# Forward transform of a sample run inside the convolution loop of the next sample, third convolution with one PSUM bank

**Profiler page.** One profiled execution on the slowest core, in us unless ns is written; L12 is line 12 of the kernel. 1 busy time (PEld: TensorE's weight loads), 2 busy tenths in 40 slices (PEclk: granted clock), 3 DMA queues, 4 the chain that ended last, 5 costly groups with the idle time before them and its releaser, 6 DMA issues. The chain is left out here.

```text
span 4658.3 us, 121171 instructions
## 1 busy us (share of the span) xinstructions
PE 4319.9 (93%) x40114; PEld 2689.2 (58%) x40114; DVE 2766.9 (59%) x4426; ACT 3312.9 (71%) x6225; POOL 1800.2 (39%) x2099
## 2 busy tenths in 40 slices
PE   4999999999999999999999999999678877999998
PEld 2545554454545555554454545445477777888887
DVE  4555555555555555555555555555589975565555
ACT  3878888787878878788787888778578876333333
POOL 4465564555555555554545556455300000000000
PEclk9999999999999999999999999999899999999999
DMA  5877777786778777777786777778799978999999
GB/s 143 199 175 180 186 195 174 174 197 170 184 182 193 178 179 185 184 188 181 176 199 167 187 186 189 172 174 196 242 367 342 340 277 347 390 404 400 394 401 381
DMA packets 676835, 1092.21 MB, mean 234 GB/s; under 512 B 117520, under 2 KB 548400, under 8 KB 616560
## 3 DMA queue, kind: packets, MB, share of 16 engines
q1 hardware_dynamic: 675952, 1090.82, 81.4%
q10 hardware_dynamic: 768, 0.26, 0.0%
HBM read 763.44 MB, written 327.43 MB: 234 GB/s over the span
## 5 line engine op out<-in xcount | busy, mean ns | idle before, releaser
L370 PE MATMUL bank<-ring_B,w_now 128*64 128x512 f16 (+1 forms) x14283 | 3112.1, 379 | 93.2 <-DVE w_now L580 47.0
L370 PE MATMUL bank<-ring_A,w_now 128*64 128x512 f16 (+1 forms) x14283 | 3112.2, 379 | 0.0
L370 PEld LDWEIGHTS bank<-ring_B,w_now 128*64 128x64 f16 x14283 | 1557.3, 110 | 1531.8 <-issue 55.9
L370 PEld LDWEIGHTS bank<-ring_A,w_now 128*64 128x64 f16 x14283 | 1558.5, 110 | 41.3
L593 DVE SCALAR_TENSOR_TENSOR ring_A<-bank,ring_A 128x512 f16<-128x512 f32 (+1 forms) x1027 | 697.7, 679 | 1193.3 <-ACT ring_A L438 1160.9
L308 ACT COPY ring_B<-ring_A 64x516 f32<-64x516 f32 x1590 | 988.2, 621 | 533.8 <-DVE ring_A L593 421.6
L310 ACT COPY ring_B<-ring_A 64x516 f32<-64x516 f32 x1059 | 658.5, 622 | 12.3
L438 ACT ACTIVATE ring_A<-bank 128x512 f16<-128x512 f32 (+1 forms) x1027 | 600.6, 585 | 48.3 <-PE bank L370 30.4
L743 POOL TENSOR_TENSOR ring_A<-xn,ring_A 128x512 f16<-128x512 f32 x515 | 581.5, 1129 | 94.6 <-POOL xn L741 93.8
L1414 PE MATMUL i_ob<-i_back,i_u 128*128 128x256 f32 x2048 | 530.3, 381 | 13.8 <-ACT i_u L1440 11.0
L1469 DVE SCALAR_TENSOR_TENSOR i_ot<-i_ob,i_bias_bc,i_xt 128x512 f32<-128x512 f32 x512 | 362.8, 747 | 299.4 <-DMA i_xt<-x 204.3
(11 more groups left out here) (160 smaller groups left out, 4470.7 us busy)
## 6 DMA issues: line engine op xcount, KB each, us to landing
f_xt<-x SPq DMA_DIRECT2D x128, 1024.0 KB, 7.3
i_xt<-x SPq DMA_DIRECT2D x128, 1024.0 KB, 16.5
out<-i_ot SPq DMA_DIRECT2D x128, 1024.0 KB, 14.1
st_in_A<-in_x SPq DMA_DIRECT2D x65, 1024.0 KB, 7.4
st_in_B<-in_x SPq DMA_DIRECT2D x65, 1024.0 KB, 7.7
x_in_A<-in_x SPq DMA_DIRECT2D x324, 192.0 KB, 3.9
res_A<-in_x SPq DMA_DIRECT2D x324, 192.0 KB, 5.1
res_B<-in_x SPq DMA_DIRECT2D x324, 192.0 KB, 5.0
```

Source lines behind the costliest of these rows:

```text
L370: last = nc.tensor.matmul(dst[64 * half:64 * half + 64, 0:nb * IMG], w_now[n][:, w, 64 * dx:64 * dx + 64], r[side][:, kind, s0:s0 + nb, dx ...
```

**Starting point.**

| what | us |
|---|---|
| median of 3 runs | 4654.07 (4653.11 to 4660.08) |
| span of the profiled execution | 4658.3 |
| PE busy | 4319.9 (93%) |
| ACT busy | 3312.9 (71%) |
| DVE busy | 2766.9 (59%) |
| POOL busy | 1800.2 (39%) |

**Reference program.**

```python
# layer 0: group norm, then three 3x3 convolutions whose weights are mixed per sample
gap = x.mean(axis=(2, 3)); h = relu(gap @ w_c1.T)
coeff = softmax((h @ w_c2.T).reshape(B, 32, 4) / 30, axis=2)
w1, w2, w3 = (einsum('boe,eoc->boc', coeff, w) for w in (weight1, weight2, weight3))
x = x + conv(conv(conv(gn(x), w1), w2), w3)
# layer 1: group norm, then a Hartley transform of which 64 x 64 modes are kept and mixed
X = dht2d(gn(x)); Xr = flip_periodic(X)                  # dht2d: fft2, real - imag
even, odd = (Xc + Xrc) / 2, (Xc - Xrc) / 2               # the 64 x 64 cuts
total = einsum('bixy,ioxy->boxy', even, weight) + einsum('bixy,ioxy->boxy', odd, flip_periodic(weight))
x = x + dht2d(pad(total), is_inverse=True) + bias
```

**Patch.**

`build_forward` is gone. The convolution stage runs sample 0 alone; from sample 1 on, the loop over a sample also transforms the sample before it: SP reads groups of its image (`load_image`) through two buffers, GpSimd makes the high part (`image_hi`), VectorE the low part (`image_lo`), TensorE's work comes behind the third convolution of every third step, VectorE and ScalarE evict it. Sample 15 is transformed behind the loop, with the high part on ScalarE. The scales of layer 1 are computed per sample at its start. The modes are stored per sample. To free a PSUM bank, the third convolution has one bank and waits for its own eviction. The mix stage loads all its weights itself.

```diff
-        bank = [[ps(f"bank{n}{i}", [P, 512]) for i in range(2)] for n in range(3)]
+        bank = [[ps(f"bank{n}{i}", [P, 512]) for i in range(2)] for n in range(2)]
+        bank.append([ps("bank20", [P, 512])] * 2)
+        small_ps = ps("small_ps", [P, 512])
+        f_b = [prep_ps, prep_ps2]
@@ sync
+            def load_image(f, n0, g):
+                sp.wait_ge(f_lo, n0 * 2 + (2 * g + 1))
+                sp.dma_start(f_xt[g % 2], xv[f, :, 4 * g:4 * g + 4, :]).then_inc(f_here[g % 2], 16)
+            def store_modes(f, n0, g):
+                sp.wait_ge(f_got, n0 + (g + 2))
+                sp.dma_start(f_d[:, :, 4 * g:4 * g + 4, :, f, :]...., f_s[g % 2]....).then_inc(f_out[g % 2], 16)
...
+                for i in range(4):
+                    for g, buf in ((2 * i + 1, "A"), (2 * i + 2, "B")):
+                        if forward and i < 3:
+                            load_image(f, fn, g + 1)
                         sp.wait_ge(x1_ready, n0 + (3 * g + 1) + 1)
                         store_out(buf, s, 6 * g - 4)
                         sp.wait_ge(lo_ready[0], n0 + (3 * g + 3) + 1)
+                        load_x(buf, s, 6 * (g + 2), 6 if g < 8 else 4)
                         load_res(buf, s, 6 * (g + 2) - 4)
...
+                        if forward and i:
+                            store_modes(f, fn, g - 3)
@@ tensor
-                pe.wait_ge(emptied, (count if first else count - 1) + 1)
+                pe.wait_ge(emptied, (count if first or n == 2 else count - 1) + 1)
...
+            def transforms(fn, i):
+                over_w(-2, fn + i * 2)
+                over_h(-1, fn + i * 2)
+            def transforms_later(fn, i):
+                over_w(-1, fn + i * 2)
+                over_h(0, fn + i * 2)
...
+                        for t in range(3, 9):
+                            step(ni, t, {3: (None, None, lambda: transforms(fi, 0)), 6: (None, None, lambda: transforms_later(fi, 0))
+                                         }.get(t, (None, None, None)))
@@ scalar
+                            if t == 4:
+                                take_modes(-2, fi, out_before)
+                            if t == 7:
+                                take_modes(-1, fi, out_before)
                             step(ni, t)
@@ vector: between the low parts of the second and the third ring
+                        extras = {5: lambda: image_lo(g, 0, fn), 6: lambda: image_lo(g, 1, fn), 7: lambda: take_y(g, fn, f),
+                                  8: lambda: image_lo(g + 1, 0, fn)}
+                        if i:
+                            extras |= {3: lambda: image_lo(g - 1, 1, fn), 4: lambda: take_y(g - 1, fn, f)}
@@ gpsimd
+            def image_hi(g, j, n):
+                if j == 0:
+                    pool.wait_ge(f_here[g % 2], n * 8 + (8 * (g - g % 2) + 16))
+                    pool.wait_ge(f_yps, n + (g + 1))
+                part = lambda t: t[:, 2 * j:2 * j + 2, :].rearrange("p c w -> p (c w)")
+                ch = 4 * g + 2 * j
+                nc.gpsimd.tensor_scalar(part(f_xh[g % 2]), part(f_xt[g % 2]), f_norm[:, ch:ch + 1], None, ALU.mult).then_inc(f_hi, 1)
@@ build_mix
-                    for t in range(T):
-                        load_weights(sp, turned_d, k, t, wt[k % 2], w_here[k % 2])
+                for t in range(T):
+                    load_weights(sp, turned_d, k, t, wt[k % 2], w_here[k % 2])
@@ build
-            build_forward(nc, x1, x1_stats, spec, modes, middle, turned, wt, S)
```

More of the change, by code:

```diff
@@ L72, in build_convs @@
         cst = sb("cst", [P, NCONST])
-        same_group, to_group, to_channel, ident = (cst[:, i * P:(i + 1) * P] for i in range(4))
+        same_group, to_group, to_channel, ident, groupq = (cst[:, i * P:(i + 1) * P] for i in range(5))
         mask = lambda i: cst[:, 5 * P + i:5 * P + i + 1]
@@ L224, in load_first @@
                     load_stat(buf, s2, g - 1)
[L226 to L250, removed]
@@ new lines, in store_middle, with x1_in_dram, sample @@
+            def store_middle(f):
+                sp.wait_ge(mid_got, f + 2)
+                sp.dma_start(fm_d[f], f_mid).then_inc(mid_out, 16)
+            def x1_in_dram(s):
+                for k, n in (("C", 1), ("A", 5), ("B", 5), ("D", 1)):
+                    sp.wait_ge(stored[k], s * (64 * n) + 1)
+            def sample(s, half, forward):
+                snap = (lambda v: v) if isinstance(s, int) else sp.snap
+                nxt = snap((s + 1) % S)
+                n0 = snap(s * NCH)
+                sp.wait_ge(turned, s * 8 + 1)
+                for j in range(ROWS):
+                    y = snap((s * -ROWS + (3 * M // 2 - j)) % (M // 2) + M // 2) if half else s * ROWS + j
+                    sp.dma_start(w_rows[j * C:(j + 1) * C, :, 0:M], mode_w[:, :, bass.ds(y, 1), :].rearrange("i o a x -> i o (a x)")
+                                 ).then_inc(rows_here, 16)
+                if forward:
+                    f, fn = snap(s - 1), snap(s * 8 - 8)
+                    x1_in_dram(s)
+                    load_image(f, fn, 0)
+                    load_image(f, fn, 1)
+                for i in range(4):
+                    for g, buf in ((2 * i + 1, "A"), (2 * i + 2, "B")):
+                        if forward and i < 3:
+                            load_image(f, fn, g + 1)
@@ L274, in _ @@
[L274 to L286, removed]
+                nxt2 = snap((s + 2) % S)
+                sp.wait_ge(stat_read, s * 8 + 8)
+                sp.sem_inc(passed, 1)
+                for g, buf, done in ((1, "A", 9), (2, "B", 10)):
+                    sp.wait_ge(x1_ready, n0 + (3 * done + 1) + 1)
+                    store_out(buf, s, 6 * done - 4)
+                    load_x(buf, nxt, 6 * g, 6)
+                    load_res(buf, nxt, 6 * g - 4)
+                    load_stat(buf, nxt2, g - 1)
+                    if forward:
+                        store_modes(f, fn, 5 + g)
@@ new lines, in sample @@
+                sp.wait_ge(turned, s * 8 + 9)
+                r0 = snap(s * ROWS - half * (M // 2)) if half else s * ROWS
+                for i, at in ((0, half), (1, 1 - half)):
+                    for j in range(ROWS):
+                        sp.dma_start(turned_d[bass.ds(r0 + j, 1), i, at].rearrange("a i x -> (a i) x"),
+                                     w_cols[i][j * C:(j + 1) * C].rearrange("p x o -> p (x o)")).then_inc(turned_out, 16)
+                sp.wait_ge(x1_ready, n0 + NCH + 1)
@@ new lines, in sample @@
+                for q in range(Q):
+                    b, n = edge(q)[1]
+                    sp.dma_start(shifted(x1s, s, q, 62 + b, n), out["D"][q * C:(q + 1) * C, b:b + n, :]).then_inc(stored["D"], 16)
+                if forward:
+                    store_middle(f)
+            sp.wait_ge(res_zeroed, 1)
+            load_first(0, 1 % S)
+            sp.wait_ge(first_done, 1)
+            sp.dma_start(f_cst, spec[:, 0:OFF_BACK]).then_inc(spec_here, 16)
+            sp.dma_start(f_pick[:], spec[:, OFF_PICK:OFF_PICK + C]).then_inc(spec_here, 16)
@@ L288, in _ @@
+            sample(0, 0, False)
+            for half, a, b in ((0, 1, S // 2), (1, S // 2, S)):
+                with sp.Fori(a, b) as s:
+                    sample(s, half, True)
+            f, fn = S - 1, 8 * (S - 1)
+            x1_in_dram(S)
+            for g in range(3):
+                load_image(f, fn, g)
+            for g in range(8):
+                if g < 5:
+                    load_image(f, fn, g + 3)
+                store_modes(f, fn, g)
+            store_middle(f)
             for k, n in (("C", 1), ("A", 5), ("B", 5), ("D", 1)):
-                sp.wait_ge(stored[k], 64 * n * S + 1)
@@ L294, in _ @@
                     sp.wait_ge(st_here[k], 16 * (4 * S + 1))
-            sp.wait_ge(stored_stats, 16)
             sp.wait_ge(turned_out, 128 * S + 1)
+            for i in range(2):
+                sp.wait_ge(f_out[i], 64 * S + 1)
+            sp.wait_ge(mid_out, 16 * S + 1)
         def taps_view(m, n, dx):
@@ L374, in conv, with over_h, over_w, middle @@
                 last.then_inc(conv_done[n], 1)
+            def over_h(g, n):
+                pe.wait_ge(f_lo, n * 2 + (2 * g + 5))
+                pe.wait_ge(f_yok, n + (g + 1))
+                for wc in range(2):
+                    for c in range(4):
+                        dst = f_b[wc][:, c * NH:(c + 1) * NH]
+                        for a in range(2):
+                            cols = slice(a * IMG + wc * P, a * IMG + (wc + 1) * P)
+                            nc.tensor.matmul(dst, f_xh[g % 2][:, c, cols], f_wave[:, 0, a], start=(a == 0), stop=False)
+                            nc.tensor.matmul(dst, f_xh[g % 2][:, c, cols], f_wave[:, 1, a], start=False, stop=False)
+                            last = nc.tensor.matmul(dst, f_xl[g % 2][:, c, cols], f_wave[:, 0, a], start=False, stop=(a == 1))
+                last.then_inc(f_yps, 1)
+            def over_w(g, n):
+                pe.wait_ge(f_yok, n + (g + 2))
```

(277 more changed lines are left out.)

435 lines of the change are left out of this document (98 added, 337 removed).

**Estimate beforehand.** TensorE was taken to bound the convolution stage, but not the forward stage. The terms 4654 - 455 + 332 + 60 + 12 gave 4603 us; with 25 us allowed for new waits the forecast was 4628 us, range 4585 to 4700.

**After the run.** New time over old: 1.0802, so slower.

| kernel | median us | range | ratio to before, 95% interval |
|---|---|---|---|
| before, same chip | 4654.27 | 4653.11 to 4660.08 | |
| changed | 5027.01 | 5019.0 to 5035.43 | 1.0802 [1.0783, 1.082] |

The change makes the kernel 373 us slower. The forecast was 4628 us.

The account below looks back on a forecast made before the run.

Parts of the forecast that it names:

- the one on new waits: Convolution stage: GpSimd's input queues behind 1 MB image loads, wider steps hide most delay; 25 us, shared with the single bank.
- the way to the other side: Convolution stage: late input stops TensorE about 0.7 us in 11 groups a sample, 115 us, time near 4718; slower 0.26.
- The rest of the sum: Whole kernel, apart from new waits: 4654 less 455 removed, plus 332 TensorE work, 60 last sample, 12 weights, giving 4603 us.
- 332 of added TensorE work: Convolution loop: TensorE's forward work, 22.1 us a sample, added to 15 turns that TensorE bounds, 332 us.
- 25 of waits: Convolution stage: allowance of 25 us for both late input behind image loads and the third convolution's single bank.
- The stretch that the change removes: The separate forward stage, from 3330 to 3785 us, taken away by the change: 455 us less.
- The last sample's transform alone: Behind the loop: the last sample runs alone with two buffers, about 11 us per two groups, 60 us with filling and scales.
- 12 us for weights in the mix stage: Mix stage: it now loads its first 4 MB of weights itself, at 348 GB/s, adding 12 us.
- one that was feared: Third convolution's single bank: evicted two convolutions before it is needed; shares the 25 us allowed for new waits.
- the estimated 1.54: Loop on GpSimd: each high part takes about 1.54 us, twice 772 ns for half the elements, and fits into waiting time.

**Why the prediction was wrong.**

The forecast was 4628 us, faster; the kernel took 5027 us against 4654, slower.

**The main cause is the place of one transfer in SP's queue.** The load of the next image group stands ahead of the store of the sum and of the load of the convolution's input, and SP works its queue in order, as the traced times of its entries show. The load may go only when VectorE has made the low part of an older image group, an operation one step later than the sum that the store waits for; in a traced group the store left 4.8 us after its data were ready, with the load behind the input 0.2 us after. With the same transfer issued behind the input load the kernel took 4606 us in place of 5027, 421 us less, and 1% less than the kernel before. With the wait alone put back ahead of the store the kernel took 4839 us, so the wait accounts for 233 us. The other 188 us come with the load itself in front of the store and the input, which then land in 5.5 and 4.7 to 5.6 us in place of 3.2 and 3.9 to 4.0.

**The step that failed** was the one on new waits: it saw that image loads would queue ahead of the input, and then held that "the wider steps with transforms should hide most of the delay" and allowed 25 us. It counted the volume of the loads and not what each load waits for; that wait, one step later than the store's own, is nowhere in it. Nor was the slack of the input measured: the kernel before, given only one later wait in the same place, starts its stores 3.1 us late and loses 247 us, 2.6 us in each of 96 groups, without any transform. The wider steps hide a part and not most: with the wait alone ahead of the store, the stores started about 4.1 us late and the kernel lost 233 us, 2.6 us in each of the 90 groups with an image load. With the load ahead too it lost 421 us, 4.7 us in each. The same lateness appeared in the prediction as the way to the other side, at 0.7 us of standstill in 11 groups of a sample. The trace has 282 us of standstills for ring copies in samples 1 to 15, 3.1 us for each of the 90 groups, and a lower clock with them.

**The clock was not counted.** The granted clock is 0.96 in the loop, against 0.98 before, and the mean of a convolution's matmul rises from 379 to 386 ns; over the kernel TensorE is busy 114 us longer than with the image load issued late (4435.9 against 4321.8 us), where the clock is at 0.98 again. So 114 of the 421 us are slower matmuls and the rest is idle time. The fall of the clock went with the standstills, but not in proportion: with the wait alone ahead of the store TensorE still stood 159 us for ring copies in place of 282, the clock was 0.98, and TensorE was busy 4361.6 us, which is 40 us of the 114. The other 74 us came with the load itself ahead.

**The rest of the sum came near, with errors that partly cancel.** With the load issued late the last matmul of the convolution stage starts at 3681 us, 376 us later than before (3305), where the sum had 332 of added TensorE work and 25 of waits. The stretch that the change removes was taken as 455 us, from 3330 to 3785; for TensorE it is 488 us, from the last convolution at 3305 to the last forward matmul's end at 3792. The last sample's transform alone took 62 us (3681 to 3743), as forecast. Of the 12 us for weights in the mix stage 3 showed: from the end of the forward work to the last mixing matmul it is 155 us before (3792 to 3947) and 158 with the late load (3743 to 3901).

**A cost that was missed and one that was feared.** The sample loop's body on TensorE grew. At its start TensorE stood up to 7 us for nothing that the profile shows; such waits are 103 us in all, also with the late load. The kernel before with six steps written out ahead of its inner loop, and no other change, had 93.8 us of them and took 59 us more; the instructions fetched in one queue rose from 0.38 to 3.13 MB. That the convolution stage with the late load nonetheless grew by only 19 us more than the sum had is in part luck: the 25 us were allowed for other waits, and beside the new stops waits for ring copies (38 us before) are gone and those for weights fell from 37 to 19 us. The single bank cost nothing: alone in the kernel before it took 4646 against 4650 us.

The Trainium skill, "Runtime: NRT & Kernel Launch", section "Instruction fetch mechanics", gives TensorE's instruction memory as 2048 instructions, and says that a taken branch to a target outside the current window of two pages waits until the target page is fetched. With a matmul and its weight load counted as two, 15 steps of 54 matmuls are 1620 and 21 steps 2268, an estimate to be held against that page's 2048. The trace agrees with that size in that only the longer body shows waits put down to issue in the loop, 93.8 us in 15 waits. Two pages are 512 instructions by the page's 256 for one, and by that window the shorter body would stop too, which it does not here. Where between the two lengths the stops begin was not tried.

**GpSimd's high part** took 2.84 us, not the estimated 1.54, which came from a row that multiplies and adds. Written in that form it took 1.42 us, and with the image load late the time stayed (4604.93 against 4605.93 us). With the load ahead VectorE's low parts waited 267 us for these high parts; how much of the wait ahead of the store is GpSimd's was not tried.

**What to carry to other kernels.**

When work is folded into a loop that one engine bounds, its transfers belong behind those that feed the loop, and each new wait in an issuing engine's queue has to be set against the event that the next entry waits for: in which step of the loop is each of them made? Before adding anything, measure the slack of the loop's input, by one later wait in its load: here 3 us of lateness already cost 2.6 us a group. Interleaving also lengthens the loop body, and that is a cost to look for where the loop turns back to its start.

**What the runs showed of the hardware.**

- A multiply alone on GpSimd over 128x1024 (f32 to f16) took 2838 ns; the same as multiply and add of zero took 1416 ns.
- A loop body on TensorE that grew from 15 to 21 steps brought stops of up to 7.0 us where the loop turns, put down to issue, and 3.13 MB through an instruction queue in place of 0.38; the shorter body had no such stops.
- A megabyte issued ahead of a 192 KB store raised the store's landing from 3.2 to 5.5 us.
- Waits of TensorE for ring copies of 282 us in samples 1 to 15 went with a granted clock of 0.96 there, against 0.98 in the same matmuls without them. With 159 us of such waits it was 0.98.
